# Transposes of 128x128 done as two of 64 token rows each, in a windowed-attention transformer

## What was changed

A transpose of a 128x128 tile becomes two matmuls against a 64x64 part of the identity: token rows 0 to 63 in the upper half of the array, rows 64 to 127 in the lower half, one into each bank of the pair. Each bank then holds one half of the tokens for all eight blocks, where it held all tokens for four blocks; the evictions write to the matching places. The keys, queries, probabilities and outputs are all turned this way. A group waits once for all its inputs and banks, and raises its semaphore by 2 at its end, where each bank had its own wait and its own increment.

```diff
--- before.py
+++ after.py
@@ -598,29 +598,30 @@
                     pe.wait_ge(u_read, (t + int(turned_next)) * QC + 3 + g)
                     three_terms(pu[g], j, QC + g, vu_done)
 
+            def transpose_halves(banks, tile_of, done):
+
+                for i in range(8):
+                    for g in range(2):
+                        rows = slice(g * HALF, (g + 1) * HALF)
+                        mm = nc.tensor.transpose(banks[g][:, i * HALF:(i + 1) * HALF], tile_of(i, rows), idn[rows, rows])
+                mm.then_inc(done, 2)
+
             def turn(j, t, part, cs):
 
-                for c in cs:
-                    pe.wait_ge(norm_done, t * QC + c + 1)
-                    if c >= 2:
-                        pe.wait_ge(qk_evac, t * QC + c - 1)
-                    elif part != "first":
-                        pe.wait_ge(ot_evac, (t - 2) * 2 - (1 - c))
-                    for i in range(4):
-                        mm = nc.tensor.transpose(pt[c % 2][:, i * P:(i + 1) * P],
-                                                 rt[:, j % 2, c, i * P:(i + 1) * P], idn[:, :])
-                    mm.then_inc(tr_done, 1)
+                pe.wait_ge(norm_done, t * QC + cs[-1] + 1)
+                if cs[0] == 2:
+                    pe.wait_ge(qk_evac, t * QC + 2)
+                elif part != "first":
+                    pe.wait_ge(ot_evac, (t - 2) * 2)
+                apart(pe)
+                transpose_halves(pt, lambda i, rows: rt[rows, j % 2, cs[0] + i // 4, i % 4 * P:(i % 4 + 1) * P], tr_done)
 
             def turn_probabilities(j, t, part):
                 pe.wait_ge(exp_done, t * 2 + 2)
                 if part != "first":
                     pe.wait_ge(on_done, t * 2)
-                for g in range(2):
-                    for i in range(4):
-                        c = 4 * g + i
-                        mm = nc.tensor.transpose(px[g][:, i * P:(i + 1) * P],
-                                                 pr[:, j % 2, c, :, :].rearrange("p a s -> p (a s)"), idn[:, :])
-                    mm.then_inc(pt_done, 1)
+                apart(pe)
+                transpose_halves(px, lambda i, rows: pr[rows, j % 2, i, :, :].rearrange("p a s -> p (a s)"), pt_done)
 
             def apply(j, t, pair, after_output, heads):
 
@@ -647,12 +648,10 @@
             def turn_output(t, after_turn):
                 if after_turn:
                     pe.wait_ge(qk_evac, (t + 2) * QC + QC)
-                for g in range(2):
-                    pe.wait_ge(on_done, t * 2 + g + 1)
-                    for i in range(4):
-                        mm = nc.tensor.transpose(pt[g][:, i * P:(i + 1) * P],
-                                                 o[:, g, 2 * i:2 * i + 2, :].rearrange("p a d -> p (a d)"), idn[:, :])
-                    mm.then_inc(ot_done, 1)
+                pe.wait_ge(on_done, t * 2 + 2)
+                apart(pe)
+                transpose_halves(pt, lambda i, rows: o[rows, i // 4, i % 4 * 2:i % 4 * 2 + 2, :].rearrange("p a d -> p (a d)"),
+                                 ot_done)
 
             def project_output(j, t, after_turn):
 
@@ -844,11 +843,12 @@
 
                 for c in cs:
                     act.wait_ge(tr_done, t * QC + c + 1)
+                    at = c % 2 * HALF
                     if c < 2:
-                        dst = kT[:, 4 * c:4 * c + 4, j % 2 * P:(j % 2 + 1) * P]
+                        dst = kT[:, :, j % 2 * P + at:j % 2 * P + at + HALF]
                     else:
-                        dst = qT[:, j % 2, 4 * (c - 2):4 * (c - 2) + 4, :]
-                    act.activation(dst, pt[c % 2][:, :].rearrange("p (i t) -> p i t", t=P), ACT.Copy).then_inc(qk_evac, 1)
+                        dst = qT[:, j % 2, :, at:at + HALF]
+                    act.activation(dst, pt[c % 2][:, :].rearrange("p (i t) -> p i t", t=HALF), ACT.Copy).then_inc(qk_evac, 1)
 
             def attention_step(part, j, t0, l, b, h):
                 t = t0 + j
@@ -857,13 +857,13 @@
                 if has[4]:
                     for g in range(2):
                         act.wait_ge(ot_done, (t - 4) * 2 + g + 1)
-                        act.activation(oT[:, at[4] % 2, 4 * g:4 * g + 4, :],
-                                       pt[g][:, :].rearrange("p (i t) -> p i t", t=P), ACT.Copy).then_inc(ot_evac, 1)
+                        act.activation(oT[:, at[4] % 2, :, g * HALF:(g + 1) * HALF],
+                                       pt[g][:, :].rearrange("p (i t) -> p i t", t=HALF), ACT.Copy).then_inc(ot_evac, 1)
                 if has[3]:
                     for g in range(2):
                         act.wait_ge(pt_done, (t - 3) * 2 + g + 1)
-                        act.activation(pT[:, 4 * g:4 * g + 4, :], px[g][:, :].rearrange("p (i t) -> p i t", t=P), ACT.Copy)\
-                            .then_inc(pt_evac, 1)
+                        act.activation(pT[:, :, g * HALF:(g + 1) * HALF],
+                                       px[g][:, :].rearrange("p (i t) -> p i t", t=HALF), ACT.Copy).then_inc(pt_evac, 1)
                 if has[0]:
                     square(j, t, part, (0, 1))
                 if has[2]:
```

## The program it belongs to

```python
for i in range(6):                                   # DIM 128, 16 heads of 64, window 32
    t = shift_tokens(x)                              # second half of the features from the token before
    q, k, v = split(t @ Wqkv[i])                     # 1024 columns each
    q, k = l2norm(q) * qs, l2norm(k) * ks            # per head, then rotary embedding
    attn = softmax(mask(8 * q @ k_window.T))         # 32 queries see their window and the one before
    x = (attn @ v_window) @ Wo[i] + x
    t = layernorm(shift_tokens(x)) ; a, gate = split(t @ W1[i] + b1[i])
    x = (a * gelu(gate)) @ W2[i] + b2[i] + x
```

## Where the time went without the edit

| | before |
|---|---|
| time, median of 3 runs | 3788.52 us (3787.88 to 3791.19) |
| profiled execution: its time | 3784.48 us |
| profiled execution: its span | 3782.5 us |
| granted TensorE clock, mean | 0.981 |
| PE (TensorE matmul) busy | 3308.6 us, 87% |
| DVE (VectorE) busy | 2982.3 us, 79% |
| ACT (ScalarE) busy | 2631.0 us, 70% |
| POOL (GpSimd) busy | 2097.7 us, 55% |
| transposes of keys and queries, L610 | 3072, 279 ns each, 414.6 us busy |

### Profiler output for the unedited kernel

The page is one execution under the profiler, slowest core; times in us unless marked ns, Lnnn a source line. Parts: engine busy times, 40 slices in busy tenths (PEclk is TensorE's granted clock), DMA queues, the critical chain, the costliest instruction groups (busy, mean ns, idle before and its releaser), DMA issues. The chain is left out here.

```text
span 3782.5 us, 168005 instructions
## 1 busy us (share of the span) xinstructions
PE 3308.6 (87%) x64464; PEld 2545.8 (67%) x64464; DVE 2982.3 (79%) x6906; ACT 2631.0 (70%) x9425; POOL 2097.7 (55%) x1958
## 2 busy tenths in 40 slices
PE   7599998889999979999888999997999998999986
PEld 4477777567777657777657777765777765777774
DVE  4688887688888578888668888758888857888866
ACT  4477777377777557777647777746777755888863
POOL 1455555665555555555465555555555556555643
PEclk9799999999999999999999999999999999999998
DMA  1011111011111111111102111201111111111110
GB/s 62 18 51 50 50 50 51 31 52 50 50 50 50 42 38 52 50 50 50 59 16 53 50 50 50 56 25 50 50 50 50 50 50 32 51 50 53 53 37 22
DMA packets 109797, 175.28 MB, mean 46 GB/s; under 512 B 26160, under 2 KB 32432, under 8 KB 108848
## 3 DMA queue, kind: packets, MB, share of 16 engines
q1 hardware_dynamic: 109616, 172.88, 16.8%
HBM read 19.69 MB, written 2.10 MB: 6 GB/s over the span
## 5 line engine op out<-in xcount | busy, mean ns | idle before, releaser
L421 POOL TENSOR_TENSOR rt<-rt,tmp 128x512 f32<-128x512 f32 x768 | 971.7, 1286 | 736.4 <-DVE tmp L1033 736.0
L426 POOL TENSOR_TENSOR rt<-rt,rn 128x512 f32<-128x512 f32 x768 | 786.4, 1053 | 526.4 <-DVE rn L1062 526.4
L839 ACT ACTIVATE pr<-bank,mx 128x64 f32<-128x64 f32 x3072 | 913.7, 335 | 9.9 <-DVE mx L1068 9.8
L581 PE MATMUL bank<-w_hi,x_lo 128*128 128x512 f32 x1152 | 536.4, 466 | 321.1 <-DVE tmp L1033 208.4
L830 ACT ACTIVATE sq<-bank 128x512 f32<-128x512 f32 x768 | 451.7, 600 | 375.6 <-PE bank L583 303.6
L839 ACT ACTIVATION_READ_ACCUMULATOR pr<-bank,mx 128x1 f32 x3072 | 704.2, 230 | 0.0
L1032 DVE TENSOR_TENSOR rt<-bank,tab 128x512 f32<-128x512 f32 x768 | 526.8, 686 | 200.3 <-ACT sq L830 189.5
L581 PEld LDWEIGHTS bank<-w_hi,x_lo 128*128 128x128 f32 x1152 | 219.5, 191 | 499.1 <-DVE tmp L1033 332.9
L1033 DVE TENSOR_TENSOR tmp<-bank,tab 128x512 f32<-128x512 f32 x768 | 522.4, 680 | 0.0
L1042 DVE TENSOR_REDUCE ss<-sq 128x8 f32<-128x512 f32 x768 | 490.8, 680 | 33.4 <-ACT sq L830 15.4
L583 PE MATMUL bank<-w_hi,x_hi 128*128 128x512 f32 x1152 | 461.3, 400 | 0.0
(11 more groups left out here) (129 smaller groups left out, 6365.2 us busy)
## 6 DMA issues: line engine op xcount, KB each, us to landing
vw<-v SPq DMA_DIRECT2D x768, 64.0 KB
vw<-v SPq DMA_DIRECT2D x384, 128.0 KB
vwx<-v SPq DMA_DIRECT2D x384, 128.0 KB
w_in<-wqkv SPq DMA_DIRECT2D x6, 1536.0 KB, 6.1
wo_s<-wo SPq DMA_DIRECT2D x6, 512.0 KB, 7.3
out<-x SPq DMA_DIRECT2D x8, 256.0 KB, 2.3
w_s<-w SPq DMA_DIRECT2D x6, 341.0 KB, 3.0
w_s<-w SPq DMA_DIRECT2D x6, 192.0 KB, 2.8
```

The lines of the kernel that those rows point to most:

```text
L421: pool.tensor_tensor(r, r, tmp[:, c % 2, :], ALU.add).then_inc(rope_done, 1)
L426: pool.tensor_tensor(r, r, per_head(rn[:, j % 2, c, :]), ALU.mult).then_inc(norm_done, 1)
L581: nc.tensor.matmul(bank_[:, :], lo, w_h, start=True, stop=False)
L839: e = act.activation(pr[:, j % 2, c, par, :], ps[par][:, c * SLOTS:(c + 1) * SLOTS], ACT.Exp, bias=mx[:, j % 2, par, c:c + 1], accum_out=r ...
```

## Timing with the edit

Slower: a run takes 0.8% more time than it did.

| | before | after |
|---|---|---|
| median of the comparison | 3788.2 us (3787.51 to 3791.19) | 3817.97 us (3814.17 to 3826.36) |
| ratio | | 1.008, 95% interval 1.006 to 1.010 |
| profiled execution: time / span | 3784.48 / 3782.5 us | 3814.17 / 3812.4 us |
| granted TensorE clock, mean | 0.981 | 0.961 |

What follows compares the result with a forecast made beforehand. The prediction took the attention loop to be bound by a ring starting on VectorE, with little of TensorE's saving on the path. Shorter row-maxima waits, with filling and draining either way, summed to about 5 us less: 3783 us, range 3750 to 3822.

Steps and rivals of the forecast that it cites:

- The ring through VectorE: Attention loop: VectorE's x_lo, TensorE's first projection chunk, ScalarE's squares, VectorE's rotation bound it; 2.16 us from x_lo's end to rotation.
- shorter waits of the row maxima: Attention loop: row maxima wait for scores 0.08 us a tile, at most 15 us over 192 tiles; sum about 5 us less.
- The halves overlap, and a group of eight falls to about 0.5 us: TensorE's transposes: array halves overlap, a group falls from about 0.97 us; four groups save some 1.7 us per tile.
- The strongest way to slower: Loop transposes: no overlap, costly tile-shape switch; groups grow 0.1 us, costing 38 us, giving 3825 us; slower by over 0.2%: 0.26.
- Filling and draining, "perhaps some us, either way": Six layers' filling and draining: evictions starting only when both banks are full and waits for both input halves, some us either way.

## Looking back

### Why the prediction was wrong on the sign, and right on the loop

**The main cause of the 30 us** is where TensorE's unrolled code lies in its instruction stream, not the half transposes. With 64 tiny matmuls put once at the program's start, which only shift the code behind them by 128 instructions, the changed kernel took 3789.8 us against 3786.3 us for the kernel before on the same chip (ratio 1.0007, 0.9997 to 1.0016). The same shift made the kernel before slow: 3813.1 us (ratio 1.0069). The change adds 64 TensorE instructions per tile (32 matmuls and their weight loads) and so moved all code; it happened to move it to a bad place.

**How placement costs time.** Call the stretch from a layer's last x_lo (VectorE's low part of the input, one per tile) to the next layer's first a drain. Its code is not a loop and is run once per layer. There TensorE stops with nothing recorded to wait for, for up to 2.6 us at a time, and in many drains its granted clock falls to half (1.2 GHz) during such a stop or behind it. Over the drains of the first five layers, stops and lost clock (one minus the granted clock, times the time) sum to 10.4 us before, 36.4 us after, 13.6 us for the changed kernel shifted by 128 instructions and 31.7 us for the kernel before shifted by 128. Those drains took 580.4, 602.0, 582.9 and 602.0 us. After the last layer's last tile another 9.9 us were lost; in the profiled execution of the shifted changed kernel, the slowest of ten, 8.4 us of these were still there.

The queue that carries instructions brought 119 pieces in 1.95 MB, 16.4 KB each. All 44 stops of over 1 us that the eleven traces have between 12 and 50 us behind a layer's last x_lo ended 1.20 to 1.60 us after such a piece had landed, where the pieces come 5.5 us apart. So the long stops look like waits for instructions. The Trainium skill (Runtime: NRT & Kernel Launch, Instruction fetch mechanics) says that an engine's instructions are refilled in blocks of 16 KiB, and that a taken branch to code outside the window held has to wait for its block; the size agrees with the row. No run here shows whether a branch plays a part, nor why a piece comes late at one position of the code and in time at another. With the key and query transposes of the loop issued twice, 64 more TensorE instructions per tile, 349 pieces came, with stops of up to 4.0 us in the loop of the first five layers; the last layer, a second copy of the loop with as many instructions, had none of it and took 60.9 us for four tiles with and without the repeats.

**The ring through VectorE sets the loop, and TensorE isn't on it: right.** From the end of x_lo to the rotation that waits for the squares it is 2.16 us before and after, and four tiles of the loop take 63.0 us in both in the first five layers, though the transposes became shorter. All loops with their filling took 2906.4 us before and 2906.8 us after, so the 5 us that were to be gained from shorter waits of the row maxima did not appear.

**The halves overlap, and a group of eight falls to about 0.5 us: right in kind, a little short in size.** It fell from 0.97 to between 0.55 and 0.59 us, about 1.6 us a tile over four groups (the prediction had 1.7, where its own figures give 1.9); TensorE's busy time fell by 175 us. TensorE now waits for x_lo instead, 194.9 us in place of 102.4.

**The strongest way to slower, that the halves don't overlap: wrong.** It named about the right time, 3825 us (its sum gives 3827), for a reason that didn't occur.

**Filling and draining, "perhaps some us, either way": this is the step that failed.** This term was put at about nothing in the sum. It measured +31.5 us (21.6 in five drains, 9.9 behind the last layer), of which the change's own part in the drains is about nothing or a small gain: with the single wait and increment per group but whole transposes the kernel took 3800.1 us, 13 us more, but the shorter groups seem to take that back, as the drains without stops and lost clock show (570.0 us before, 579.3 with whole transposes and the single wait, 565.6 after). The prediction looked at no drain, so it saw neither that TensorE already stopped there for 0.7 to 2.2 us per layer before the change, nor that the clock could fall there; and it had no term for code that moves. The range, 3750 to 3822 us, held the time, but only because the range was wide: the forecast was 5 us faster and the result 30 us slower.

**What stays open.** Why some drains fall to half clock and others don't: before the change one drain with stops of 2.2 us kept full clock, and in the shifted changed kernel three drains fell with stops of only 0.9 to 1.2 us. It is not the loop: in that kernel the clock in the first five loops was 0.98 to 0.99, as after the change, and with repeated matmuls that kept it at 1.00 the kernel still took 3814.4 us; small fillers in the drain as well gave 3821.1 us. These fillers moved the code too, so they do not test what a filler does at an unchanged position. Only the position of the code was shown to matter, by three positions of the kernel after and two of the kernel before.

### What to carry to other kernels

When work is taken off an engine that isn't on the loop's ring, expect nothing from the loop, and read the stretches that run once, where pipelines fill and drain, before giving a sign. When a result of under 1% goes the wrong way and the trace shows stops without a releaser, look whether pieces of instructions land just ahead of their ends, and shift the code by some dummy instructions (128 here; 64 changed nothing in the time), in both kernels, before blaming or praising the change: here position alone was worth 28 us in one kernel and 27 us in the other. Small instructions added to a loop body can cost time where the code is fetched again, even if the engine has time to spare: the repeated transposes cost nothing in one copy of the loop and 6 to 10 us per four tiles in most of the other.

### What the runs showed of the hardware

- The same TensorE program, shifted by 128 instructions, differs by 0.7%, in either direction (3816 to 3818 against 3790 us; 3786 against 3813 us).
- Two half-array transposes into two banks do overlap: 16 of 64 rows took 0.55 to 0.59 us where 8 of 128 rows took 0.97 us.
- A stop of TensorE that the profile puts down to "issue", over 1 us long, ended 1.20 to 1.60 us after a 16 KB piece had landed on the instruction queue, in all 44 cases behind a layer's last tile.
- The last layer's loop, a second copy of the same code, took 61.7 us for four tiles before and 60.9 us after, where the other layers' loop stayed at 63.0 us in both; why was not tried.
